# Layer 3's attention: centred output weights, squares on ScalarE, the residual's addition on GpSimd

### What is the reference?

```python
def layer_norm(t, g, eps=1e-05):
    mean = jnp.mean(t, axis=-1, keepdims=True)
    var = jnp.mean((t - mean) ** 2, axis=-1, keepdims=True)
    return (t - mean) * jax.lax.rsqrt(var + eps) * g
...
out = jnp.einsum('bhij,bhjd->bhid', attn, v)
out = out.transpose(0, 2, 1, 3).reshape(b, -1, INNER)
out = out @ Wout
return layer_norm(out, g_out)
...
x = x + _L2_xattn_ref(_layernorm(x, axis=-1), ctx_768, mask_BxS2_bf1, ...)
x = x + _L2_ffn_ref(_layernorm(x, axis=-1), ...)
```

### What was edited?

The output weights of the layer get their row means subtracted on the chip: VectorE makes the means after layer 2's attention, GpSimd adds their negatives to the weights ahead of layer 3's preparation. The projected tile then has mean zero. ScalarE squares it and accumulates the variance, GpSimd adds epsilon and takes the power, VectorE multiplies the tile by both factors in one instruction, and GpSimd adds the result to the residual. The statistics of the new residual move to the first half of a later pass, and TensorE's wait before the projection is for the multiplication.

```diff
@@ TensorE
+                    pe.wait_ge(wo_centred, 1)
...
-                    if hf == 0:
+                    if hf == 0 and l == 2:
+                        wait(pe, o_scaled, t - 1)
+                    elif hf == 0:
                         wait_from(pe, stats_done, T * (2 * l + 1), t - 1)
@@ ScalarE
+                def o_square(t, par):
+                    act.wait_ge(out_ready, t0 + t + 1)
+                    wait(act, o_rstd, t - 1)
+                    A(OQ[:, :], PS[:, 6 + par, 0:D], ACT.Square, scale=float(D ** -0.5), accum_out=OV[:, par, :]).then_inc(o_var, 1)
...
                         if hf == 0 and not (isinstance(t, int) and t >= T - 2):
                             x_norm(t + 2, ph % 2)
+                        if l == 2 and hf == 0 and not (isinstance(t, int) and t <= lag):
+                            o_square(t - lag - 1, before_by(l, ph, lag + 1) % 2)
@@ GpSimd
                     pool.wait_ge(vb_ready, BLOCKS0[2])
+                    pool.wait_ge(wo_mean, 1)
+                    wo = AW[:, 3072:4096].rearrange("p (c d) -> p c d", d=D)
+                    g.tensor_tensor(wo, wo, OM[:, :].unsqueeze(2).to_broadcast([P, 8, D]), ALU.add).then_inc(wo_centred, 1)
...
                 def o_pow(t, par):
+                    pool.wait_ge(o_var, t + 1)
+                    g.tensor_tensor(OE[:, par, :], OV[:, par, :], EPS[:, :], ALU.add).then_inc(o_eps, 1)
                     pool.wait_ge(o_eps, t + 1)
                     g.tensor_tensor(OR[:, par, :], OE[:, par, :], NH[:, 0:1], ALU.pow).then_inc(o_rstd, 1)
+                def o_add(t, par):
+                    pool.wait_ge(o_scaled, t + 1)
+                    g.tensor_tensor(X[:, at(t, 1), :].rearrange("p a d -> p (a d)"), X[:, at(t, 1), :].rearrange("p a d -> p (a d)"),
+                                    OT[:, par, :], ALU.add).then_inc(upd_done, 1)
                 def body(t, ph):
                     if l == 2 and not (isinstance(t, int) and t <= lag):
                         o_pow(t - lag - 1, (ph + 1) % 2)
+                    if l == 2 and not (isinstance(t, int) and t <= lag + 1):
+                        o_add(t - lag - 2, ph % 2)
                     for hf in range(H):
                         normalise(t, ph, hf)
                 in_groups(pool, l, body)
+                if l == 2:
+                    o_add(T - lag - 2, (T - lag - 2) % 2)
                 powers(2 * l + 1, 0)
                 if l == 2:
                     for t in range(T - lag - 1, T):
                         o_pow(t, t % 2)
+                        o_add(t, t % 2)
@@ VectorE
                     else:
-                        v.bn_stats(O6[:, par, :], o)
-                        dve.drain()
-                        v.bn_aggr(O2[:, par, :], O6[:, par, :]).then_inc(o_chain, 1)
-                        dve.wait_ge(o_chain, 2 * t + 1)
-                        v.tensor_scalar(OE[:, par, :], O2[:, par, 1:2], LN_EPS, None, ALU.add).then_inc(o_eps, 1)
-                        v.scalar_tensor_tensor(out=OT[:, par, :], in0=o, scalar=O2[:, par, 0:1], in1=g_out,
-                                               op0=ALU.subtract, op1=ALU.mult).then_inc(o_chain, 1)
+                        dve.wait_ge(o_rstd, t + 1)
+                        wait(dve, upd_done, t0 + t - 1)
+                        v.scalar_tensor_tensor(out=OT[:, par, :], in0=o, scalar=OR[:, par, 0:1], in1=g_out,
+                                               op0=ALU.mult, op1=ALU.mult).then_inc(o_scaled, 1)
                 def end_update(t, par):
-                    if l == 2:
-                        dve.wait_ge(o_rstd, t + 1)
-                        dve.wait_ge(o_chain, 2 * t + 2)
-                        v.scalar_tensor_tensor(out=X[:, t, :], in0=OT[:, par, :], scalar=OR[:, par, 0:1], in1=X[:, t, :],
-                                               op0=ALU.mult, op1=ALU.add).then_inc(upd_done, 1)
                     dve.wait_ge(upd_done, t0 + t + 1)
                     stats(t)
...
                         shift(t, ph, hf)
                         if l == 2 and hf == H - 1 and updating:
-                            end_update(done, before_by(l, ph, lag + 1) % 2)
+                            begin_update(done, before_by(l, ph, lag + 1) % 2)
                         if hf or not first:
                             invert(*before_)
-                        if hf == 0 and updating:
+                        if l == 2 and hf == 0 and updating and not (isinstance(t, int) and done < 1):
+                            end_update(done - 1, ph % 2)
+                        if l != 2 and hf == 0 and updating:
                             begin_update(done, before_by(l, ph, lag + 1) % 2)
...
                 variances(2 * l + 1, 0)
+                if l == 2:
+                    end_update(T - lag - 2, 0)
                 for t in range(T - lag - 1, T):
                     begin_update(t, t % 2)
                     end_update(t, t % 2)
...
                 front(l, 1)
+                if l == 1:
+                    dve.wait_ge(aw_in[2], 16)
+                    v.tensor_reduce(OM[:, :], AW[:, 3072:4096].rearrange("p (c d) -> p c d", d=D), AX.X, ALU.add).then_inc(wo_sum, 1)
+                    dve.wait_ge(wo_sum, 1)
+                    v.tensor_scalar(OM[:, :], OM[:, :], -1.0 / D, None, ALU.mult).then_inc(wo_mean, 1)
                 router(l)
```

More of the change, by code:

```diff
@@ L165, in fused_decoder_kernel @@
         OT = sb("OT", [P, 2, D])
-        O6 = sb("O6", [P, 2, 6])
-        O2 = sb("O2", [P, 2, 2])
+        OQ = sb("OQ", [P, D])
+        OV = sb("OV", [P, 2, 1])
         OR = sb("OR", [P, 2, 1])
         OE = sb("OE", [P, 2, 1])
+        OM = sb("OM", [P, 8])
+        EPS = sb("EPS", [P, 1])
         GS = sb("GS", [P, 2, 512])
@@ L223, in fused_decoder_kernel @@
         pte_last = sem("pte_last")
-        o_chain, o_eps, o_rstd = sem("o_chain"), sem("o_eps"), sem("o_rstd")
+        o_var, o_eps, o_rstd, o_scaled = sem("o_var"), sem("o_eps"), sem("o_rstd"), sem("o_scaled")
+        wo_sum, wo_mean, wo_centred = sem("wo_sum"), sem("wo_mean"), sem("wo_centred")
         zero_made, slots_clear, r_idx, scattered = sem("zero_made"), sem("slots_clear"), sem("r_idx"), sem("scattered")
@@ L1062, in attention @@
                         p_out(t, hf)
+                        if l == 2 and hf == 0:
+                            o_square(t - 1, (t - 1) % 2)
                         for j in keys_between(l, t, hf):
                             keys(l + 1, j)
+                if l == 2:
+                    o_square(T - 1, 1)
             def front(l):
@@ L1408, in _ @@
             g.memset(XS[:, 0, :, :], 0.0).then_inc(xs_blank, 1)
+            g.memset(EPS[:, :], LN_EPS).then_inc(nh_made, 1)
             g.memset(NH[:, :], -0.5).then_inc(nh_made, 1)
-            pool.wait_ge(nh_made, 1)
+            pool.wait_ge(nh_made, 2)
             pool.wait_ge(const_in, 80)
```

### What does the profiler show before the change?

How to read it: one execution, slowest core, us unless ns; L and a number is a source line. 1 busy time by engine, 2 the same in 40 slices (tenths; PEclk the granted TensorE clock), 3 DMA queues, 4 the chain that set the end, 5 groups by cost and what they waited for, 6 DMA issues and landing times.

```text
span 1020.3 us, 16703 instructions
## 1 busy us (share of the span) xinstructions
PE 822.5 (81%) x5142; PEld 671.9 (66%) x5142; DVE 589.1 (58%) x1482; ACT 443.0 (43%) x1053; POOL 387.2 (38%) x385
## 2 busy tenths in 40 slices
PE   5989998899978968389758887499899983389991
PEld 2768885899966754246637676377667762388981
DVE  3078884355517964212369998633388987255444
ACT  3655554666635535123535443132456640143430
POOL 1324442111113464726434444510334430657741
PEclk9999997999999976789969998699979995599996
DMA  9520000000012000134400000000000010422314
GB/s 303 170 83 1 0 1 1 1 0 0 1 63 93 1 1 29 41 89 145 152 17 2 0 0 1 0 2 0 0 1 1 1 32 11 38 77 74 104 58 135
DMA packets 32279, 44.08 MB, mean 43 GB/s; under 512 B 3826, under 2 KB 24596, under 8 KB 31458
## 3 DMA queue, kind: packets, MB, share of 16 engines
q1 hardware_dynamic: 27618, 35.38, 10.9%
q0 software_dynamic: 4608, 8.02, 3.4%
HBM read 29.61 MB, written 15.25 MB: 44 GB/s over the span
## 4 chain that ended last, share of the span: by engine, by line
PE 52%; issue 16%; DVE 14%; POOL 7%; ACT 6%; DMA 2%; DVEq 0%; SPq 0%; POOLq 0%; ACTq 0%
PE PS L613 7%; PE PS L535 5%; PE PS L584 4%; PE PS L890 4%; PE PS L747 3%; PE PS L593 2%; POOL slots L1389 2%; POOL PR L1288 2%; PE PS L826 2%; PE PS L726 2%; PE PS L727 2%; PE PS L725 2%; PE PS L880 2%; PE PS L736 2%; PE PS L874 2%
## 5 line engine op out<-in xcount | busy, mean ns | idle before, releaser
L1288 POOL TENSOR_TENSOR PR<-PR,RI 128x616 f32<-128x616 f32 (+1 forms) x112 | 136.8, 1221 | 240.6 <-DVE RI L1544 240.6
L613 PE MATMUL PS<-VW,PT 128*128 128x128 f32 (+5 forms) x1120 | 155.2, 287 | 26.1 <-DVE ST L1500 15.6
L613 PEld LDWEIGHTS PS<-VW,PT 128*128 128x128 f32 (+2 forms) x1120 | 137.3, 195 | 48.1 <-issue 18.9
L1023 ACT ACTIVATE PT<-PS 128x512 f32<-128x512 f32 x112 | 66.8, 596 | 142.2 <-PE PS L598 142.1
L1516 DVE TENSOR_REDUCE MX<-PS 128x8 f32<-128x616 f32 (+1 forms) x112 | 89.0, 794 | 66.9 <-PE PS L584 57.8
L1877 DVE TENSOR_TENSOR HS<-PS,GS 128x384 f32<-128x384 f32 (+2 forms) x80 | 42.4, 530 | 106.1 <-ACT GS L1157 106.1
L584 PE MATMUL PS<-G,XTB 128*128 (+3 forms) x320 | 101.0, 441 | 3.3 <-DVE PR L1527 3.2
L1533 DVE TENSOR_REDUCE RS<-PR 128x8 f32<-128x616 f32 (+1 forms) x112 | 88.7, 792 | 10.1 <-ACT PR L1031 6.3
L1031 ACT ACTIVATE PR<-PR 128x616 f32<-128x616 f32 (+1 forms) x112 | 81.1, 724 | 27.6 <-DVE PR L1527 20.7
L584 PEld LDWEIGHTS PS<-G,XTB 128*128 128x128 f32 x320 | 55.6, 195 | 44.1 <-issue 41.7
L1779 DVE SCALAR_TENSOR_TENSOR HS<-PS,W,GS 128x128 f32<-128x128 f32 x144 | 41.6, 345 | 56.9 <-ACT GS L1096 56.9
(11 more groups left out here) (242 smaller groups left out, 1740.9 us busy)
## 6 DMA issues: line engine op xcount, KB each, us to landing
WS<-in_ew SPq DMA_DIRECT2D x8, 768.0 KB, 4.5
made<-XS SPq DMA_DIRECT2D x2, 2048.0 KB, 21.0
AW<-in_aw SPq DMA_DIRECT2D x2, 2048.0 KB, 7.6
RW<-made SPq DMA_DIRECT2D x16, 256.0 KB, 5.0
WS<-in_ew SPq DMA_DIRECT2D x8, 384.0 KB, 3.2
slots<-XS SPq DMA_DIRECT2D x1, 2064.0 KB, 14.2
XS<-slots SPq DMA_DIRECT2D x8, 258.0 KB, 3.0
AW<-in_aw SPq DMA_DIRECT2D x2, 1024.0 KB, 10.0
```

What stands on the lines that cost most here:

```text
L613: op = mm(acc, PT[0:m, c, :], VW[0:m, batch_of(t), hf * 5 + c, :], start=(hf == 0 and c == 0), stop=end)
L1023: A(PT[:, 0:4, :], PS[:, 4, :].rearrange("p (c n) -> p c n", n=P), ACT.Copy).then_inc(pte_ready, 1)
L1288: g.tensor_tensor(p, p, RI[:, q, :].unsqueeze(2).to_broadcast([P, 8, KEYS[l]]), ALU.mult).then_inc(prob_ready, 1)
```

### What were the times without the change?

| | before |
|---|---|
| median of three runs | 1028.46 us |
| profiled execution, its time | 1022.36 us |
| profiled execution, its span | 1020.3 us |
| TensorE busy | 822.5 us (81%) |
| VectorE busy | 589.1 us (58%) |
| ScalarE busy | 443.0 us (43%) |
| GpSimd busy | 387.2 us (38%) |
| VectorE busy from 541 to 628 us (steady part of this attention) | 80.58 of 87 us |
| TensorE busy in the same stretch, granted clock | 71.91 of 87 us, 1.00 |

### Faster or slower?

The edit cost 2.0% of the run time.

The changed kernel took 1048.10 us (median of four runs, 1044.74 to 1050.20) against 1028.59 us for the kernel before (four runs, 1023.66 to 1029.21). The ratio is 1.0197, with a 95% interval of 1.0154 to 1.0241: it is slower by about 20 us.

The account below looks back on a forecast made before the run. VectorE was taken to bound layer 3's attention at 6.94 us a tile. Twelve waits (+15 us) and small terms summed to +16 us, taken a little lower for run-to-run spread: 1043 us, between 1034 and 1052 us.

Parts of the forecast that it names:

- The main cause: Layer 3's attention: VectorE's statistics of tile t-4 wait for GpSimd's addition, queued behind normalisation and power; 2.5 us lost a tile.
- The VectorE work saved: Layer 3's attention: statistics, average, epsilon and centring leave VectorE, 0.90 us; without other effects a tile falls to about 5.9 us.
- the tile with the wait: Steady tile of layer 3's attention: 2.5 us of VectorE's time lost against 1.2 us won, near 8.2 us.
- A kernel in which the addition comes in time: Rival: GpSimd adds before VectorE asks, thirteen tiles win 1.1 us, kernel near 1015 us; chance of faster 0.07.
- From the reciprocal's start to the statistics' start: VectorE in layer 3's attention: statistics start about 2.65 us after the reciprocal instead of about 0.1 us.
- The epsilon: GpSimd's epsilon of tile t-3, between normalisation and addition in layer 3's attention: estimated at 0.2 us.
- the addition of 128 columns: GpSimd's addition to the residual in layer 3's attention: estimated at 0.3 us from the normalisation's 1.23 us for 624 columns.
- the twelve tiles with the wait: Layer 3's attention: twelve tiles have the wait for GpSimd's addition, +15 us together.
- The first update, which has no wait: Layer 3's attention: the first update, without the wait, wins 1 us.
- the last three tiles: End of layer 3's attention: the drain of the last three tiles loses about 1 us.
- the price of centring the output weights ahead of the loop: Before layer 3's keys: GpSimd's 2 us addition and wait for means delay TensorE's preparation, about 1 us past its slack.

### Why was the prediction right, and which terms it mis-sized?

The prediction said 1043 us, between 1034 and 1052, and slower with a chance of 0.90; the kernel took 1048.1 us, 2.0% more than before (1.5% to 2.4%).

The main cause is the one that it named. After the change VectorE reaches the statistics of a tile right behind a reciprocal, and they wait for GpSimd's addition, which GpSimd's program puts behind the normalisation that needs this reciprocal, an epsilon and a power. VectorE, which bounded the loop before, stands idle in each of twelve tiles, 2.76 us in ten of them and 2.54 us in the last two. With the statistics moved half a pass later on VectorE, and nothing else altered, the wait is gone and the kernel takes 0.9934 of the kernel before; with the addition moved half a pass earlier on GpSimd instead it takes 0.9925; with the addition only ahead of the epsilon and the power the wait is 1.98 us and the kernel takes 1.0104. So the place of one instruction in one engine's program decides between a gain of 0.7% and a loss of 2.0%.

The VectorE work saved was sized nearly right, but not alike in every place. Without the wait a tile was to fall from 6.94 to about 5.9 us, by 1.0 us; the sum for the tile with the wait counted 1.2 us as won. With the wait removed in either way the tile is 6.09 and 6.00 us: 0.85 and 0.94 us are won. One reason shows in these two kernels: the statistics start 0.25 to 0.33 us after the start of their reciprocal even when nothing holds them, where 0.1 us was said. A kernel in which the addition comes in time was put near 1015 us, 13 us below the kernel before; these two lie 7.5 and 8.1 us below it. In their traces layer 3's attention wins 10.5 and 11.4 us, and the stretch ahead of it, with the centring, takes back 3.4 and 4.3 us.

The tile with the wait was sized too short: near 8.2 us was said, 8.65 us measured. From the reciprocal's start to the statistics' start, 2.65 us was said and 2.96 us came (604.00 to 606.96). The epsilon at 0.19 us was as estimated; the addition of 128 columns took 0.45 us, not the 0.3 us that was scaled from 624 columns, and from its start VectorE took 0.71 us to resume. The 0.4 us that were missing in the tile are both terms of its sum: 0.94 us won instead of 1.2 us, and 2.65 us lost (8.65 less 6.00) instead of 2.5 us. Over the twelve tiles with the wait, the spacings of the reciprocals add up to 102.74 us after and 82.17 us before: +20.6 us where the sum had +15 us. The first update, which has no wait, won 0.9 us (1 us was said), and the last three tiles lost 1.05 us up to the first rows of the feed-forward norm, 0.6 us up to the end of the last update (about 1 us was said). Layer 3's attention, up to those first rows, went from 114.7 to 135.1 us.

The step that failed is the price of centring the output weights ahead of the loop: "about 1 us past its slack", by way of TensorE's preparation. In the traces the stretch up to layer 3's attention grew by 3.7 us (160.33 to 164.06), and by 3.4 us with the centring of the weights put alone into the kernel before, which took 1.5 us more by the medians and 0.31% more by the ratio (0.09% to 0.52%). What was missed is a way by which GpSimd's later work reaches VectorE directly. GpSimd's long addition to the keys started at 376.58 instead of 372.12 us; 2.2 us of that is the late start of the whole execution, the rest the wait for the weights' means and the addition to the weights, 1.89 us (2 us was estimated). It ended at 381.54 us, and until then an instruction of the router on VectorE was held. In the kernel before, the two instructions of that router stage have these durations in ns, shortest, median and longest, and these starts of the first and the last:

```profile
L1453 DVE TENSOR_TENSOR SM<-SM x2: 176/440/704, 376.4 to 377.1; 128x16 f32<-128x16 f32 x2
```

The same two in the kernel after:

```profile
L1488 DVE TENSOR_TENSOR SM<-SM x2: 174/1566/2959, 378.6 to 381.6; 128x16 f32<-128x16 f32 x2
```

The first of them took 2.96 us instead of 0.70 us: 2.25 us more on the router's path, where TensorE's preparation had been the only path priced. The instructions behind it kept this delay. The other 1.5 us of the stretch came in three steps in the feed-forward part behind the router, the largest, 0.8 us, before the rows that DMA brings back are added to the residual; they were not traced to an instruction.

A possible cause of the longer tile that the traces rule out is that VectorE and GpSimd disturb each other in the loop. The Trainium skill (Perfetto Trace Analysis, Optimizing Scalar/DVE Operations) warns that moving work from VectorE to GpSimd might not help because they share a port of SBUF. Here VectorE's large instructions have the same mean in layer 3's attention before and after, 0.791 and 0.794 us for the sums, 0.798 and 0.798 us for the subtractions, and moving the work did help by 0.7% once the order was right.

That the forecast time came as near as it did is in part luck. In the profiled pair layer 3's attention and the stretch ahead of it grew by 24.1 us together (20.4 and 3.7 us), where the forecast had 16 us for them, while the medians lie 19.5 us apart; the executions of the kernel before spread from 1022.4 to 1029.2 us, and no run settles the rest.

Left open, of the profiled execution: the 2.6 us by which its first attention began later, and the 3.1 us by which layer 4's attention was longer. The latter goes with a lower granted clock early in that stretch (0.50 from 10 to 20 us into it, against 0.68 to 0.69), in three of the five kernels that carry the centring and not in the kernel before; the stretch was 103.2 and 103.4 us in the two kernels without the wait and 100.3 us with a wait of 1.98 us, so the wait does not set it. No run isolated it.

### What carries over to other kernels?

When work is moved to an engine that has time to spare, write down that engine's program in order and look for the instruction which the giver will wait for: here it stood behind a normalisation that the giver had itself released 0.28 us earlier, and the bounding engine paid for the whole queue in each tile. A wait of this kind is removed without taking any work out: let the consumer ask half a pass later, or place the moved instruction in a gap where the helper stands idle. Price one-off preparation by every engine that it delays, not only by the one that consumes it.

### What did the runs show of the hardware?

One small VectorE instruction of layer 2's router, an elementwise operation (TENSOR_TENSOR) on two 128x16 operands in SBUF, took 2.96 us where the next one of the same shape took 0.17 us; it started at 378.61 us and ended at 381.57 us, 0.03 us after GpSimd's 4.96 us addition (376.58 to 381.54) ended. In the kernel before it took 0.70 us and ended at 377.11 us, with GpSimd's addition ending at 377.08 us; with the centring of the weights put alone into the kernel before it took 2.95 us, again to 0.03 us after GpSimd's end. So VectorE's instruction was held until GpSimd's was through. The Trainium skill (SBUF — State Buffer, Who interferes with whom) states that an instruction of VectorE with two inputs in SBUF contends with a GpSimd instruction that reads SBUF, and that the one that comes second is blocked until the first ends; the three traces agree. In the loop the sums and maxima, with one input, ran beside GpSimd's normalisation at 0.79 to 0.81 us, and at 0.79 us without it.

TensorE's granted clock fell in the changed attention, from 0.97 (541.6 to 634.5 us before) to 0.86 (547.5 to 660.85 us after): ten projections that took 1.38 us at 601.04 took 2.50 us at 609.83, after TensorE had stood 2.94 us for VectorE's multiplication. The tiles were no longer for it. Cut at the first reciprocal of each tile, those from 566.5 to 635.7 us took 8.8 us at a granted clock of 0.96 to 1.00 and 8.5 us at 0.64 to 0.83, in turn: VectorE's program with its wait set them, and not TensorE.
